# Moving the second layer's weights into the edge stage, the pairs' table into the first part, and the zeros behind the parts to last

**Profile.** One profiled execution on the slowest core, in us unless ns is written; L12 is line 12 of the kernel. 1 busy time (PEld: TensorE's weight loads), 2 busy tenths in 40 slices (PEclk: granted clock), 3 DMA queues, 4 the chain that ended last, 5 costly groups with the idle time before them and its releaser, 6 DMA issues. The chain is left out here.

```text
span 5194.4 us, 113902 instructions
## 1 busy us (share of the span) xinstructions
PE 3682.1 (71%) x23652; PEld 2753.8 (53%) x23757; DVE 3390.2 (65%) x10241; ACT 2664.5 (51%) x6780; POOL 3356.2 (65%) x3412
## 2 busy tenths in 40 slices
PE   1486767788788778787675477777777777777774
PEld 1365555666666666666664344444444444444442
DVE  6385557888788878887556655555555555555555
ACT  0141113444444434444662277777777777777774
POOL 2277777777777777777000477777777777777771
PEclk8598778999999999999996655555555555555555
DMA  4775337776787656665654422232222222222224
GB/s 117 161 199 146 94 91 190 206 188 165 185 214 199 163 156 171 165 168 151 177 162 117 116 78 78 78 81 75 76 75 76 76 75 79 76 76 76 76 75 111
DMA packets 581960, 654.34 MB, mean 126 GB/s; under 512 B 95392, under 2 KB 513047, under 8 KB 581621
## 3 DMA queue, kind: packets, MB, share of 16 engines
q1 hardware_dynamic: 395183, 391.56, 29.2%
q0 software_dynamic: 109344, 227.28, 15.8%
q10 hardware_dynamic: 77094, 32.50, 2.4%
HBM read 459.58 MB, written 191.43 MB: 125 GB/s over the span
## 5 line engine op out<-in xcount | busy, mean ns | idle before, releaser
L1211 POOL DMA_INDIRECT message_rows<-m_rows,m_place x1664 | 1706.8, 1026 | 546.4 <-issue 472.1
L1633 POOL DMA_INDIRECT g_rows<-h_rows,g_place x1664 | 1598.7, 961 | 579.8 <-issue 420.6
L1802 PE MATMUL g_ps<-g_rows,g_member 128*128 128x129 f32 x3328 | 1200.2, 495 | 419.1 <-ACT g_member L1872 226.4
L1802 PEld LDWEIGHTS g_ps<-g_rows,g_member 128*128 128x128 f32 x3328 | 833.0, 311 | 710.5 <-issue 323.3
L1120 ACT COPY m_rows<-m_ps_rows 128x512 f32<-128x512 f32 x416 | 243.5, 585 | 1379.1 <-DMA message_rows<-m_rows,m_place 1157.3
L1872 ACT ACTIVATE g_member<-g_away,g_weight,g_minus 128x128 f32<-128x128 f32 x1664 | 819.9, 493 | 60.4
L1734 DVE SCALAR_TENSOR_TENSOR acc<-acc,g_shrink,g_ps 128x129 f32 x1664 | 577.6, 347 | 371.5 <-DVE acc L1734 192.7
L1057 PE MATMUL m_ps_sum<-m_back,m_match 128*128 128x128 f32 x4992 | 668.0, 284 | 155.4 <-DVE sum_rows L939 78.0
L1057 PEld LDWEIGHTS m_ps_sum<-m_back,m_match 128*128 128x128 f32 x4992 | 597.1, 194 | 191.0 <-DVE sum_rows L939 105.4
L1867 ACT ACTIVATE g_away<-iota,dst_cols 128x128 f32<-128x128 f32 x1664 | 644.4, 387 | 0.0
L1041 PE MATMUL m_ps_rows<-node_rows,m_member 128*128 x3328 | 518.2, 303 | 147.9 <-issue 133.8
(11 more groups left out here) (282 smaller groups left out, 4687.8 us busy)
## 6 DMA issues: line engine op xcount, KB each, us to landing
m_back<-message_rows SPq DMA_DIRECT2D x416, 387.0 KB
m_wide<-item_dst SPq DMA_DIRECT2D x416, 128.0 KB
g_wide<-item_dst SPq DMA_DIRECT2D x104, 512.0 KB
message_rows<-zero SPq DMA_DIRECT2D x350, 129.0 KB, 6.3
m_high<-item_high SPq DMA_DIRECT2D x416, 87.0 KB
message_rows<-m_rows,m_place POOLq DMA_INDIRECT x1664
g_rows<-h_rows,g_place POOLq DMA_INDIRECT x1664
p_pre<-pre_rows SPq DMA_DIRECT2D x14, 448.0 KB, 3.9
```

The lines of the kernel that those rows point to most:

```text
L1211: pool.indirect_dma_start(k.table_d[:], bass.IndirectOffsetOnAxis(place[:, r, t:t + 1], 0), rows[:, r, t, :], None).then_inc(landed[r], 16)
L1633: pool.indirect_dma_start(rows[:, r, j, 1:D + 2], None, k.h1_d[:], bass.IndirectOffsetOnAxis(place[:, r, j:j + 1], 0)).then_inc(row_in[r], 16)
L1802: pe.matmul(ps[:, j % BANKS, 0:D + 1], member[:, j % SLOTS], rows[:, r, j, 0:D + 1], start=True, stop=True).then_inc(summed, 1)
```

**Old kernel.**

- median of 3 runs: 5222.61 us (5217.12 to 5222.89)
- profiled execution: own time / span: 5196.06 / 5194.4 us
- GpSimd scatters of the first layer (L1211): 1,664 transfers, 1026 ns mean
- VectorE idle ahead of the statistics of x (L449), 14 groups: 16.6 us, all on the loads of x
- VectorE wait on the stores of `pre` (L950) in the first group loop: 48.5 us, one wait
- zeros behind the parts (4 stores of 258 KB), issue to landing: 6.2 us median
- tile zeros of the first part by SyncE / GpSimd: 56 / 42 stores of 129 KB

**Task.**

```python
h = relu(layernorm(x))
xc = h[dst]; neigh = xc * sigmoid(xc @ Wa + ba)
aggr = segment_sum(neigh, src)                      # summed over the edges' sources
x = x + tanh(h @ Wn + bn + aggr @ Wg + bg)
h = relu(layernorm(x))
z = concat(h[src], h[dst], emb_rel[edge_type]) @ fc.T
e = leaky_relu(z @ fc2.T)                           # one score per edge
alpha = softmax of e over the edges of each dst
x = x + segment_sum(alpha * h[src], dst) + h @ loop_weight
```

**Change tried.**

`stage_weights1` is gone; its loads, products and VectorE work stand in `stage_edges`, the VectorE work in three blocks between groups 0 and 1, 3 and 4, and 8 and 9 of the statistics of x. The search that makes the pairs' table leaves `stage_buckets` and runs in `stage_messages0` on VectorE after its first step of four groups, with its transpose and copy after the seventh. The zeros behind the parts are issued by SyncE after the tile zeros have landed, in step 0 after the `pre` stores and before the first `clear`; SyncE waits there until they have landed. GpSimd and SyncE no longer wait for them ahead of the tile zeros.

```diff
@@ stage_edges
+            sp.dma_start(fc[:], ...); fc2, w1, wg, emb the same        # ahead of the src/dst stores
+            dve.memset(emb[:, RELS // P, :], 0.0).then_inc(blank, 1)
...
+            between = {1: vectors, 4: embedded, 9: relations}
             for g in range(GROUPS):
+                if g in between:
+                    between[g]()
                 dve.wait_ge(x_in[g % 2], 16 * (g // 2 + 1))
@@ stage_edges, tensor
             pe.transpose(totals[0:BLOCKS, P:2 * P], tile_of[:], k.ident[:]).then_inc(totalled, 1)
+            pe.wait_ge(loaded, 16 * 6)
+            (3 products, RELTILES transposes, LOWS products of the old stage_weights1)
@@ stage_buckets
-            for n in range(PARTS):
-                link_up(dve.tensor_tensor(passed[:], ...)); link_up(dve.tensor_reduce(found_tile[:, n], ...))
-                link_up(dve.tensor_scalar(place[:, n], ...))
             for n in range(PARTS):
                 link_up(dve.tensor_scalar(k.end_at[:, n:n + 1], ...))
-            (5 small operations on pair_rows and past; PE transpose; ScalarE copy to k.pair_lines)
@@ stage_messages0, sync
-            sp.wait_ge(k.emptied, 16)
-            for end in load_numbers(nc, mybir.EngineType.SP, k.end_at[:], SPOTS - 2 * ALIGN):
-                sp.dma_start(k.table_d[bass.ds(end, 2 * ALIGN), :]...).then_inc(ended, 16)
...
+            def ends():
+                sp.wait_ge(k.emptied, 16)
+                sp.wait_ge(begun, 16 * (TILES - POOLED))
+                sp.wait_ge(poured, 16 * POOLED)
+                for end in load_numbers(nc, mybir.EngineType.SP, k.end_at[:], SPOTS - 2 * ALIGN):
+                    sp.dma_start(k.table_d[bass.ds(end, 2 * ALIGN), :]...).then_inc(ended, 16)
+                sp.wait_ge(ended, 16 * PARTS)
             def zeros():
-                sp.wait_ge(ended, 16 * PARTS)
...
                     if makes:
                         keep(RING * i + r, r, i)
...
+                if isinstance(i, int) and i == 0:
+                    ends()
                 if clears:
                     clear(i, n)
@@ stage_messages0, vector
             step(0, 0, False, True)
+            tables()
             with dve.Fori(1, MADE + 1) as i:
@@ stage_messages0, gpsimd
-            pool.wait_ge(ended, 16 * PARTS)
             for a in range(0, POOLED, 14):
@@ build
                     stage_edges(nc, k, x, w)
-                stage_weights1(nc, k, w)
```

More of the change, by code:

```diff
@@ L338, in _, with stage_edges @@
                     sp.wait_ge(loaded, 16)
-def stage_edges(nc, k, x):
+def stage_edges(nc, k, x, w):
     with ExitStack() as ctx:
@@ L369, in stage_edges @@
         spreads = c.sb("e_spreads", [P, 4, TILES])
+        fc = c.sb("w_fc", [P, 3, D])
+        fc2 = c.sb("w_fc2", [P, 1])
+        emb = c.sb("w_emb", [P, RELTILES, D])
+        embT = c.sb("w_embT", [P, LOWS, 3, HIGHS])
+        rel = c.sb("w_rel", [STACK, LOWS])
+        rel_parts = c.sb("w_rel_parts", [STACK, 3, LOWS], BF16)
+        rel_left = c.sb("w_rel_left", [STACK, 2, LOWS])
+        third = c.sb("w_third", [STACK, 3])
+        vec = c.sb("w_vec", [P, 3])
+        blank, loaded, vecs, embs, rels, took, split = (
+            c.sem("w_" + n) for n in ("blank", "loaded", "vecs", "embs", "rels", "took", "split"))
         x_in = [c.sem("e_x_in0"), c.sem("e_x_in1")]
@@ L375, in stage_edges @@
         turned = c.ps("e_turned", [P, 6, 4, P])
+        psv, pse, psr = turned[:, 0, 0], turned[:, 1], turned[:, 2, 0]
         link, packs, dsts, stored, counts, totalled, tiled, chunked, numbered, gathered = (
@@ L385, in _ @@
         def _(sp):
+            sp.dma_start(fc[:], w["L1_gnn_attn_fc_w"].rearrange("o (n i) -> o n i", n=3)).then_inc(loaded, 16)
+            sp.dma_start(fc2[:], w["L1_gnn_attn_fc2_w"].rearrange("a o -> o a")).then_inc(loaded, 16)
+            sp.dma_start(k.w1[:, 0:D], w["L1_gnn_loop_weight"]).then_inc(loaded, 16)
+            sp.dma_start(k.wg[:], w["L0_gnn_Wg_w"]).then_inc(loaded, 16)
+            sp.wait_ge(blank, 1)
+            full = RELS // P
+            sp.dma_start(emb[:, 0:full, :], w["L1_gnn_emb_rel"][0:full * P, :].rearrange("(t p) d -> p t d", p=P)).then_inc(loaded, 16)
+            sp.dma_start(emb[0:RELS - full * P, full, :], w["L1_gnn_emb_rel"][full * P:RELS, :]).then_inc(loaded, 16)
             sp.wait_ge(packs, 1)
@@ L442, in _, with vectors @@
             dve.memset(k.place_col[:, ITEMS:], 0)
+            def vectors():
+                dve.wait_ge(vecs, 1)
+                dve.tensor_copy(vec[:], psv[:, 0:3]).then_inc(took, 1)
+                dve.wait_ge(loaded, 16 * 6)
+                dve.tensor_copy(k.w1[:, D:D + 2], psv[:, 0:2]).then_inc(took, 1)
+                dve.tensor_scalar(third[:, 1:2], k.iota_p[0:STACK], float(HIGHS), None, ALU.is_ge).then_inc(took, 1)
+                dve.tensor_scalar(third[:, 2:3], k.iota_p[0:STACK], float(2 * HIGHS), None, ALU.is_ge).then_inc(took, 1)
@@ new lines, in embedded @@
+            def embedded():
+                dve.wait_ge(embs, 1)
+                by_low = pse.rearrange("p t c -> p (t c)")[:, 0:HIGHS * LOWS].rearrange("p (h l) -> p l h", l=LOWS)
+                for part in range(3):
+                    dve.tensor_copy(embT[:, :, part, :], by_low).then_inc(took, 1)
+                dve.wait_ge(took, 7)
+                dve.tensor_tensor(third[:, 0:1], third[:, 1:2], third[:, 2:3], ALU.add).then_inc(took, 1)
+                dve.tensor_tensor(third[:, 1:2], third[:, 1:2], third[:, 2:3], ALU.subtract).then_inc(took, 1)
+                dve.wait_ge(took, 9)
+                dve.scalar_tensor_tensor(k.type_row[:], third[:, 0:1], -float(HIGHS), k.iota_p[0:STACK], ALU.mult, ALU.add).then_inc(took, 1)
+                dve.wait_ge(took, 10)
+                dve.tensor_scalar(third[:, 0:1], third[:, 0:1], 0.0, None, ALU.is_equal).then_inc(took, 1)
@@ new lines, in relations @@
+            def relations():
+                dve.wait_ge(rels, 1)
+                dve.tensor_copy(rel[:], psr[0:STACK, 0:LOWS]).then_inc(took, 1)
+                dve.wait_ge(took, 12)
+                split3(dve, split, 0, rel_parts[:], rel_left[:], rel[:])
+                dve.wait_ge(split, 5)
+                dve.tensor_scalar(k.type_table[:], rel_parts[:, 0, :], third[:, 0:1], None, ALU.mult).then_inc(split, 1)
+                for part in range(1, 3):
+                    dve.wait_ge(split, 5 + part)
+                    dve.scalar_tensor_tensor(k.type_table[:], rel_parts[:, part, :], third[:, part:part + 1], k.type_table[:],
+                                             ALU.mult, ALU.add).then_inc(split, 1)
@@ L494, in _ @@
             pe.transpose(totals[0:BLOCKS, P:2 * P], tile_of[:], k.ident[:]).then_inc(totalled, 1)
+            pe.wait_ge(loaded, 16 * 6)
+            for n in range(3):
+                mm = pe.matmul(psv[:, n:n + 1], fc[:, n, :], fc2[:], start=True, stop=True)
+            mm.then_inc(vecs, 1)
+            for t in range(RELTILES):
+                mm = pe.transpose(pse[:, t, :], emb[:, t, :], k.ident[:])
+            mm.then_inc(embs, 1)
+            pe.wait_ge(took, 7)
+            for low in range(LOWS):
+                mm = pe.matmul(psr[0:STACK, low:low + 1], embT[:, low].rearrange("p a h -> p (a h)"), vec[:, 2:3],
+                               start=True, stop=True)
+            mm.then_inc(rels, 1)
+            pe.wait_ge(took, 12)
             pe.wait_ge(locals_, 1)
@@ L569, in stage_buckets @@
         need = c.sb("b_need", [P, PARTS, TILES])
-        upto = c.sb("b_upto", [P, PARTS, TILES])
+        upto = k.upto
         pair_no_i = c.sb("b_pair_no_i", [P, PB], I32)
[L572 to L577, removed]
         ps = c.ps("b_ps", [P, 512])
         ps_total = c.ps("b_ps_total", [P, 512])
[L580 to L583, removed]
+        link, hots, counted, summed, numbered, wts, bias_in, biased = (
+            c.sem("b_" + n) for n in ("link", "hots", "counted", "summed", "numbered", "wts", "bias_in", "biased"))
         block = ctx.enter_context(nc.Block())
@@ L618, in _ @@
                                              bc(lane_row[:].unsqueeze(1), [P, ITEMS // BANKED, BANKED]), ALU.is_ge, ALU.mult))
-            link_up(dve.tensor_copy(pair_no[:], pair_no_i[:]))
+            link_up(dve.tensor_copy(k.pair_no, pair_no_i[:]))
             link_up(dve.tensor_scalar(part_lo_i[:], part[:], LANES - 1, None, ALU.bitwise_and))
@@ L643, in _ @@
                 link_up(dve.tensor_tensor_scan(upto[:, n], need[:, n], need[:, n], 0.0, ALU.add, ALU.bypass))
-            link_up(dve.tensor_tensor(need[:], upto[:], need[:], ALU.subtract))
+            link_up(dve.tensor_tensor(need[:], upto, need[:], ALU.subtract))
             for n in range(PARTS):
@@ L648, in _ @@
             for n in range(PARTS):
[L649 to L652, removed]
-            for n in range(PARTS):
-                link_up(dve.tensor_scalar(k.end_at[:, n:n + 1], upto[0:1, n, TILES - 1:TILES], float(n * PAIRS), float(ALIGN), ALU.add, ALU.mult))
[L655 to L660, removed]
```

(84 more changed lines are left out.)

**After the run.** The kernel needs nearly the same time, 0.17% less.

| | before | changed |
|---|---|---|
| median of 17 runs | 5221.43 us (5213.5 to 5230.6) | 5211.37 us (5204.85 to 5218.88) |
| ratio to before, 95% interval | | 0.9983 (0.9976 to 0.9990) |
| profiled execution: own time / span | 5196.06 / 5194.4 us | 5211.37 / 5209.8 us |
| first operation of the bucket stage | 115.72 us | 101.86 us |
| first VectorE operation of the message stage | 169.76 us | 149.58 us |

The kernel became faster by about 10 us, 0.17%. The profiled execution of before, 5196 us, is 25 us under the median of its kernel and not one of its 17 timed executions, the fastest of which took 5213.5; that of the changed one is at its median. So these two traces are compared by stages and not by their spans. Scatters are counted from 0: number 112 is the first behind seven steps of sixteen.

The account below looks back on a forecast made before the run. Stages were taken as serial up to the first scatter, then GpSimd's start and starving as what counts. The terms -16 + 3.5 - 6.5 - 6 + 9 gave -16 us: 5206.5 us, range 5196 to 5217.

Parts of the forecast that it names:

- Weights stage: Between edge and bucket stages: the weights stage lies alone for 17.7 us, one barrier of about 1.7 stays, 16 us go.
- its work between the statistics of x: Edge stage: about 8 us of VectorE work, partly in idle on loads of x, delays loads; 3.5 us charged.
- Pairs' table taken out of its stage: Ahead of the message stage: about 6.5 us go; on VectorE the table falls behind step 0, where it waits for SyncE.
- Stretch of the tile zeros: Before the first scatter: four stores of 258 KB, 4.5 us, and some idle leave it; about 6 us go.
- Starving of GpSimd behind the first scatter: First loop: group 4 loads some 11 us later, GpSimd has about 3 us to spare, starves about 8; 9 us lost.
- The strongest way to the other side: First loop: GpSimd follows VectorE and SyncE, losing 3 us or more in each of seven steps; about 5225 us; slower 0.06.

Follow-up runs that it names:

- second set: Follow-up runs on another chip: the changed kernel again, 5202.1 us, and weights and table moved with the search after step 6, 5199.4; the kernel before took 5214.0.
- first set: Follow-up runs against before (5200.5 us): weights alone 5190.9, weights and table 5189.1, zeros behind the parts last, alone 5208.5, changed with those zeros in step 4 5187.7.

**Why the forecast was right in direction, and which terms were mis-sized.**

Forecast: 5206.5 us, range 5196 to 5217, 16 us faster. Measured: 5211.4, faster by 10.1 us, and by 12.0 in a second set. A gain within 0.2% had been given a chance of 0.23, a larger one 0.71; it was 0.17% (interval 0.10 to 0.24) and 0.22% (0.12 to 0.32).

The main cause of the outcome: the second layer's weights no longer stand in a stage of their own. Moved alone, they made the kernel 9.6 us faster (ratio 0.9983, 0.9974 to 0.9992), as much as the whole change within the intervals. All stages ahead of the message stage became 20.2 us shorter, but in the traces GpSimd's first seven steps of scatters took 13.9 us longer (168.0 against 154.1), because SyncE stands on the zeros behind the parts in step 0. Moved alone, those zeros made the kernel 8.0 us slower (ratio 1.0016, 1.0007 to 1.0025), with 166.9 us for those steps; with the weights alone they took 154.1. It is not shown that the stand costs the changed kernel any time in the end: with those zeros put back in front it was 11.4 us faster than before, with them issued four steps later 12.8, and the intervals of all these overlap.

- **Weights stage: 16 us gone, 3.5 charged for its work between the statistics of x.** Right: the bucket stage begins 13.9 us earlier where 12.5 were forecast, since the edge stage ends 2.1 us later, not 3.5. The work was put at 8 us of VectorE; in the trace the three blocks are 4.7 us. They take the place, in part, of waits on the loads of x, which fell from 16.6 to 14.0 us.
- **Pairs' table taken out of its stage: 6.5 us gone.** Right at its place: the message stage begins 20.2 us earlier, so 6.3 us are the table's. What failed is that its search costs nothing where it went, because VectorE waits for SyncE there: in the kernel before that wait was 2.04 us, and the search takes 6.0. It is hidden in the changed kernel (8.11 us idle behind it), but only because SyncE stands still. With the zeros put back in front, the search showed as 4.9 us in the first seven steps (159.0 against 154.1), and weights with table (11.4 us faster) beat the weights alone (9.6) by less than the intervals can tell. So the parts do not add: the table's cost and the stall overlap, and the two separate results, -11.4 and +8.0, would make -3.4; with the 4.9 us counted once that is -8.3, near the 10.1 and 12.0 measured. That reckoning is argued from the traces; no run tried it by itself.
- **Stretch of the tile zeros, shorter by 6 us because four stores leave it.** Too large, though the reason (bytes, not the place of the first store) held. GpSimd's first tile zero came 2.0 us into the message stage in place of 13.5, and the stretch did not shrink by that. In traces at 230 to 236 GB/s it lasted 80.8 to 81.0 us with the zeros behind the parts in front (three kernels) and 75.4 and 77.7 us without them, 3 to 6 us less; at 223 GB/s it lasted 84.84 us with them and 80.17 without, 4.7 less. In the first trace of the changed kernel, at 217 GB/s, it took 82.4 us, so against the trace of before nothing of this term is to be seen. The Trainium skill (DMA: Bandwidth & Descriptors, "Issuing engines are not separate DMA queues") says that transfers run on the same 16 engines whichever engine starts them; the trace agrees, with a DMA share of 1.02 and 1.03 over the stretch after and before.
- **Starving of GpSimd behind the first scatter, put at 9 us. This term was too small: it was 13.9 us, and 14.5 in a second trace.** The delay was right at its start: the load of group 4 came 14.5 us after the first scatter where it had come 3.3 us after it, 11.2 us later against the 11 forecast. But the load then took 1.2 us longer, so the place of group 3 was written 12.4 us later (26.0 us after the first scatter, 13.6 before), and about 2.4 us were to spare, not 3. Group 3's scatters so began 10.0 us later where 8 were allowed. Another 3.9 us went in the steps behind, with idles of 1 to 2.5 us, where 1 was allowed.
- **The strongest way to the other side: GpSimd loses 3 us or more in each of seven steps.** It did not happen: scatters 16 to 112 took 135.1 us against 132.1, half a microsecond for each step.

What stays open: by the traces the changed kernel is 5.0 and 6.6 us ahead at scatter 112 and 3.4 and 6.1 at scatter 415, less than the 10 and 12 that the timed runs show. Only one trace of the kernel before is there, of an execution 25 us under the median of its timed ones; a comparison at equal transfer rate was not to be had from it. Also open is where the rest of the 20.2 us went with the zeros put back in front: the stall was gone and the search took 4.9, yet 11.4 were measured. The change brings a second wait of SyncE that the forecast did not name: behind the seventh step it waits for the table's copy, which ends at 382.75, before it stores the table and loads on. By the trace this cost the changed kernel little (an idle of GpSimd of 1.19 us), but a variant with the search moved behind the seventh step lost there the 4 to 5 us that it had won.

**What to carry to other kernels.**

A store that is moved back in an issuing engine's program and waited for on the spot delays the loads behind it: ask what the issuer would have sent next, and who lives on it; moved alone, this cost 8 us, and the same stores issued four steps later gave the loop back 8 of the 14 us that it had lost, though the timed runs cannot tell the two apart. Work that is put into another engine's idle time is free only as long as something else causes that idle, and only if nobody waits for its result: test the parts apart, since neither result tells the other. Serial work ahead of a pipeline, hidden between loads that wait anyway, is kept for the larger part: the stage of weights, 13.1 us by the trace, gave 9.6 (4 to 13.5 by the interval).

**What the runs showed of the hardware beyond that.**

The stretch from the message stage's start to the first scatter, full of transfers in all eight traces (DMA share 1.00 to 1.05), ran at 230 to 236 GB/s in the trace of before and the four of the first set, and at 217 to 223 GB/s in the first trace of the changed kernel and the two of the second set. The two sets ran on two chips; whether the chip sets the rate is not shown. Two kernels that are the same up to the first scatter, with the zeros behind the parts in front, took 80.9 us for the stretch in the first set and 84.8 in the second: 4 us by this alone, in a comparison where terms of 3 to 6 us count. The kernel before took 5200 and 5214 us in these sets, and 5221 in the runs of the result.
